# Cross-attention with split operands: three heads per contraction of 97 rows, the maximum in the same pass, values placed by transfer, a new order of the steps

**Profile.** How to read it: one execution, slowest core, us unless ns; L and a number is a source line. 1 busy time by engine, 2 the same in 40 slices (tenths; PEclk the granted TensorE clock), 3 DMA queues, 4 the chain that set the end, 5 groups by cost and what they waited for, 6 DMA issues and landing times.

```text
span 235.3 us, 5481 instructions
## 1 busy us (share of the span) xinstructions
PE 192.2 (82%) x1794; PEld 110.8 (47%) x1794; DVE 161.0 (68%) x374; ACT 178.7 (76%) x319; POOL 119.3 (51%) x118
## 2 busy tenths in 40 slices
PE   0597969977360397999999999999999859799984
PEld 0152445452110144556656655666565545376663
DVE  2669658595971058987777777777878999749242
ACT  6777999667191289879999999989999916887840
POOL 2107339977930077546677666657776974100000
PEclk9996799979655589999999999999999997999999
DMA  7991005382687912431434243232300000011213
GB/s 144 311 388 23 1 19 190 98 303 62 177 291 228 332 27 70 130 92 50 133 88 124 79 128 89 75 106 83 99 1 1 3 3 0 0 47 46 89 53 128
DMA packets 39465, 25.38 MB, mean 108 GB/s; under 512 B 6270, under 2 KB 38936, under 8 KB 39448
## 3 DMA queue, kind: packets, MB, share of 16 engines
q1 hardware_dynamic: 39124, 24.94, 34.6%
q10 hardware_dynamic: 324, 0.22, 0.4%
HBM read 16.63 MB, written 8.39 MB: 106 GB/s over the span
## 4 chain that ended last, share of the span: by engine, by line
PE 47%; ACT 16%; DVE 12%; SPq 11%; DMA 5%; issue 4%; POOL 3%; ACTq 1%; DVEq 0%
PE ps L1044 10%; PE ps L1078 6%; PE ps L1029 6%; PE ps L1101 5%; PE ps L1176 5%; PE ps L1050 5%; SPq L282 3%; ACT qk L458 3%; SPq L273 3%; ACT trig_or_ffn L627 3%; PE ps L1164 3%; PE ps L1092 2%; SPq L264 2%; DMA qk_scr<-kst 2%; ACT xln_or_v L485 2%
## 5 line engine op out<-in xcount | busy, mean ns | idle before, releaser
L421 POOL TENSOR_TENSOR proj_or_probs<-ctx_or_p,proj_or_probs 128x512 f16<-128x512 f32 x64 | 73.3, 1176 | 48.7 <-ACT proj_or_probs L553 48.7
L808 DVE TENSOR_REDUCE nmax<-ps 128x8 f32<-128x512 f32 x64 | 41.2, 686 | 21.4 <-PE ps L1029 21.0
L541 ACT ACTIVATE ctx_or_p<-ps 128x512 f32<-128x512 f32 x64 | 36.0, 589 | 17.0 <-PE ps L1050 16.8
L553 ACT ACTIVATE proj_or_probs<-ctx_or_p 128x512 f16<-128x512 f32 x64 | 39.7, 624 | 0.9
L1050 PE MATMUL ps<-mgrp,pick 128*64 128x512 f16 x128 | 22.8, 395 | 11.1 <-DMA mgrp<-mrow 11.1
L384 POOL TENSOR_TENSOR rot_or_w<-prod_or_out 128x512 f32<-128x512 f32 x16 | 23.0, 1456 | 11.6 <-DVE prod_or_out L768 11.3
L1078 PE MATMUL ps<-xln_or_v,proj_or_probs 128*128 128x36 f16 x768 | 24.3, 178 | 4.1 <-POOL proj_or_probs L421 3.5
L1078 PEld LDWEIGHTS ps<-xln_or_v,proj_or_probs 128*128 128x128 f16 x768 | 23.0, 96 | 8.9 <-issue 4.7
L1029 PE MATMUL ps<-qk,qst 128*64 128x512 f16 x128 | 22.0, 415 | 5.5 <-DVE nmax L808 5.3
L1044 PE MATMUL ps<-qk,kst 128*64 128x512 f16 x128 | 25.9, 402 | 0.3 <-ACT ctx_or_p L541 0.3
L1044 PE MATMUL ps<-qk,ksw 128*64 128x512 f16 x128 | 25.5, 395 | 0.0
(11 more groups left out here) (138 smaller groups left out, 328.7 us busy)
## 6 DMA issues: line engine op xcount, KB each, us to landing
qk<-qk_scr SPq DMA_DIRECT2D x128, 32.0 KB, 1.8
qk_scr<-hl_or_h SPq DMA_DIRECT2D x4, 512.0 KB, 3.8
qst<-qk_scr SPq DMA_DIRECT2D x8, 256.0 KB, 3.0
kst<-qk_scr SPq DMA_DIRECT2D x8, 256.0 KB, 2.9
ksw<-ksw_scr SPq DMA_DIRECT2D x8, 256.0 KB, 3.4
out_y<-prod_or_out SPq DMA_DIRECT2D x8, 256.0 KB, 2.1
x_sb<-in_x SPq DMA_DIRECT2D x1, 1536.0 KB, 9.5
w2f<-in_w SPq DMA_DIRECT2D x1, 1024.0 KB, 10.4
```

Of the source, the lines that this page charges most:

```text
L421: nc.gpsimd.tensor_tensor(p_lo[:, ph % 2, cols], p32[:, g, :], p_hi[:, ph % 2, cols], ALU.subtract).then_inc(plo_ok, 1)
L541: nc.scalar.activation(p32[:, g, :], ps[:, 2 + g % 2, :], ACT.Exp, scale=SM_SCALE).then_inc(exp_ok, 1)
L553: nc.scalar.activation(p_hi[:, ph % 2, 512 * g:512 * g + 512], p32[:, g, :], ACT.Copy).then_inc(phi_ok, 1)
L808: V.tensor_reduce(nmax[:, ph % 2, HG * g:HG * g + HG], ps[:, g % 2, :].rearrange("p (h k) -> p h k", k=SEQ), AX.X, ALU.max, negate=True).t ...
```

**Old kernel.**

| what | before |
|---|---|
| time, median of 3 runs (lowest to highest) | 236.26 us (236.11 to 239.07) |
| the profiled execution: its time, its span | 237.1 us, 235.3 us |
| busy over the span: PE, DVE, ACT, POOL | 192.2, 161.0, 178.7, 119.3 us |
| 72 to 84 us: PE, DVE, ACT, POOL busy; granted clock | 3.64, 0.00, 2.75, 1.34 us of 12; 0.50 |
| 132 to 144 us: PE, DVE, ACT, POOL busy; granted clock | 12.00, 8.99, 11.02, 8.63 us of 12; 1.00 |
| share of the DMA engines, 72 to 84 and 132 to 144 us | 0.80, 0.36 |
| ScalarE per step: four copies of values, mean of one | 0.451 us (high half), 0.431 us (low half) |
| ScalarE per step: copy of the maximum, copy of the outputs | 0.250 us, 0.366 us |

**Task.**

```python
q = (layernorm(x) @ Wq).reshape(b, n, 32, 8)          # x: (32, 64, 256)
k, v = split(ctx @ Wkv, 2)                            # ctx: (32, 64, 128)
q, k = rope(q, pos), rope(k, pos)
w = softmax(einsum('bqhd,bkhd->bhqk', q, k) / sqrt(8))
x = x + einsum('bhqk,bkhd->bqhd', w, v).reshape(b, n, 256) @ Wout + bout
# feed-forward: 4-bit weights and activations (round, clip), 256 -> 1024 -> 256
h = quant(layernorm(x), s1) @ quant(W1).T + quant(b1)
x = x + quant(relu(h), s2) @ quant(W2).T + quant(b2)
```

**Change tried.** Every head now has 32 rows (high and low halves of one side against high and low and swapped halves of the other), three heads stand on 96 rows, and row 97 holds the negated maximum against ones. One pass over these rows replaces the three, and the pass for the maximum uses 96 rows. A bank of 512 columns holds eight heads, so each pass is cut into pieces of one to three heads. The scratch store writes the query halves twice, and the loads move 32 rows per head. Values with their column of ones come to the block layout by transfer, two steps at once. The logits run two steps behind the maximum, the order of work in a step is new on TensorE, ScalarE and VectorE, the first two maximum rows are sent from ScalarE's queue, and w1 and w2 are loaded later and rounded in the first four steps. Cut to its core:

```diff
+ROWS = 4 * HD
+TRIPLES = -(-HEADS // 3)
+SHARE = [min(TRIPLES, HEADS - j * TRIPLES) for j in range(3)]
+KROWS = 3 * ROWS
+SLOT_HEAD = [TRIPLES * j + g for g in range(TRIPLES) for j in range(3)][:HEADS]
...
+    v_all = sb("v_all", [P, TILES, 2, HEADS, VC], f16)
+    qk = sb("qk", [P, 2, 2, HEADS, CHUNK], f16)
+    k_st0 = sb("k_st0", [P, TRIPLES * CHUNK], f16)
+    q_st0 = sb("q_st0", [P, TRIPLES * CHUNK], f16)
...
+    def max_row_of(j):
+        return qk[KROWS:KROWS + 1, j // 2, 0, :, (j % 2) * P:(j % 2) * P + P]
+
+    def pieces(bank):
+        slots = range(bank * HG, bank * HG + HG)
+        for g in sorted({slot // 3 for slot in slots}):
+            mine = [slot for slot in slots if slot // 3 == g]
+            yield g, slice(mine[0], mine[-1] + 1), slice((mine[0] - bank * HG) * SEQ, (mine[-1] + 1 - bank * HG) * SEQ)
 
...
+            def diagonal(kind, w, j, tok0, b, done):
+                heads = slice(TRIPLES * j, TRIPLES * j + SHARE[j])
+                sp.dma_start(qk[ROWS * j:ROWS * j + ROWS, b, kind, j::3, :],
+                             qk_scr[w, heads].rearrange("h r t -> r h t")[:, :, ds(tok0, CHUNK)]).then_inc(done, 16)
+
+            def stationary(dst, w, j, tok0, b, done):
+                heads = slice(TRIPLES * j, TRIPLES * j + SHARE[j])
+                sp.dma_start(dst[b][ROWS * j:ROWS * j + ROWS, 0:SHARE[j], :],
+                             qk_scr[w, heads].rearrange("h r t -> r h t")[:, :, ds(tok0, CHUNK)]).then_inc(done, 16)
+
+            def load_max_k(tok0, b):
+                for j in range(3):
+                    diagonal(1, 1, j, tok0, b, ld_max[b])
+
+            def load_max_q(tok0, b):
+                for j in range(3):
+                    stationary(q_st, 0, j, tok0, b, ld_max[b])
+
+            def load_main(tok0, b):
+                for j in range(3):
+                    diagonal(0, 0, j, tok0, b, ld_main[b])
+                for j in range(3):
+                    stationary(k_st, 1, j, tok0, b, ld_main[b])
+
+            def load_v(tile0, b):
+                for s in range(2):
+                    rows = slice(64 * s, 64 * s + 64)
+                    sp.dma_start(vmov[rows, b, :, :, s, :].rearrange("p u i n -> p (u i) n"),
+                                 v_all[rows, ds(tile0, 2), :, :, :].rearrange("p u i h c -> p (u i) (h c)")
+                                 ).then_inc(ld_v[b], 16)
...
             store_scratch(0)
             sp.wait_ge(scr_ok[0], STORES)
             sp.wait_ge(zeros_ok, 2)
-            load_max_operands(0, 0)
+            load_max_k(0, 0)
+            load_max_q(0, 0)
             store_scratch(1)
+            sp.wait_ge(zeros_ok, 4)
+            load_main(0, 0)
+            store_scratch(2)
+            sp.wait_ge(zeros_ok, 6)
+            load_max_k(CHUNK, 1)
+            load_max_q(CHUNK, 1)
+            store_scratch(3)
+            sp.wait_ge(v_clear, 1)
+            sp.wait_ge(v_ones, 2)
+            sp.wait_ge(vhi_ok, NWIDE)
+            sp.wait_ge(vlo_ok, NWIDE)
+            load_v(0, 0)
+            sp.wait_ge(zeros_ok, 8)
+            load_main(CHUNK, 1)
+            sp.wait_ge(prod_half, 4 * NWIDE)
+            sp.dma_start(w1f.rearrange("p (k n) -> p k n", k=KD),
+                         t["w1"].rearrange("(k p) n -> p k n", p=P)).then_inc(ld_wf, 16)
             sp.wait_ge(scr_ok[1], STORES)
-            sp.wait_ge(zeros_ok, 4)
-            load_main_operands(0, 0)
-            sp.wait_ge(zeros_ok, 6)
-            load_max_operands(CHUNK, 1)
-            store_scratch(2)
-            sp.wait_ge(zeros_ok, 8)
-            load_main_operands(CHUNK, 1)
-            store_scratch(3)
+            sp.wait_ge(scr_ok[2], STORES)
+            sp.wait_ge(scr_ok[3], STORES)
+            sp.dma_start(w2f.rearrange("p (k n) -> p k n", k=FT),
...
-                if isinstance(it, int) and it == 0 and j == 0:
-                    sp.wait_ge(rows_ok, 8)
                 sp.wait_ge(m_sb, 4 * it + j + 1)
-                sp.dma_start(mgrp[0:P:32, j % 2, :, :], mrow[:, j % 2, :]).then_inc(m_row, 16)
+                sp.dma_start(max_row_of(j), mrow[:, j % 2, :]).then_inc(m_row[j % 2], 16)
...
+                first = isinstance(it, int) and it == 0
+                tok0 = it * 4 * P
+                if not first:
+                    max_row(it, 0)
+                    load_max_q(tok0 + CHUNK, 1)
+                    load_v(it * 4, 0)
+                    max_row(it, 1)
+                    load_main(tok0 + CHUNK, 1)
                 if not last:
-                    load_max_operands(it * 4 * P + 2 * CHUNK, 0)
+                    load_max_k(tok0 + 2 * CHUNK, 0)
                 max_row(it, 2)
...
                 if not last:
-                    load_main_operands(it * 4 * P + 2 * CHUNK, 0)
+                    load_max_q(tok0 + 2 * CHUNK, 0)
+                load_v(it * 4 + 2, 1)
                 max_row(it, 3)
                 if not last:
-                    load_max_operands(it * 4 * P + 3 * CHUNK, 1)
+                    load_main(tok0 + 2 * CHUNK, 0)
+                    load_max_k(tok0 + 3 * CHUNK, 1)
...
+            sp.wait_ge(m_sb, 2)
             loads(0, False)
-
...
-            def v_copy(it, j):
-
-                        last = nc.scalar.activation(dst, src, ACT.Copy)
-                last.then_inc(vm_ok, 1)
...
-                nc.scalar.activation(mrow[:, ph % 2, :], ps[0:HEADS, 6, 256:384], ACT.Copy).then_inc(m_sb, 1)
+                    act.wait_ge(m_row[ph % 2], 16 * (2 * it + ph // 2))
+                nc.scalar.activation(mrow[:, ph % 2, :], ps[0:HEADS, 7, 256:384], ACT.Copy).then_inc(m_sb, 1)
+                if isinstance(it, int) and p < 2:
+                    act.wait_ge(m_sb, p + 1)
+                    act.dma_start(max_row_of(ph), mrow[:, ph % 2, :]).then_inc(m_row[ph % 2], 16)
...
             def step(it, j):
-                l, m, tail = lagged(it, j, 1), lagged(it, j, 3), isinstance(it, int) and it == TAIL
+                l, m, o = (lagged(it, j, lag) for lag in (2, 1, 3))
                 if l:
-                    v_copy(*l)
-                    exps(*l, (0, 1))
+                    exps(*l, (0,))
                     high_probs(*l, (0,))
                 if m:
-                    oT_copy(*m)
+                    max_copy(*m)
                 if l:
-                    high_probs(*l, (1,))
-                    exps(*l, (2,))
-                if not tail:
-                    max_copy(it, j)
-                if l:
-                    high_probs(*l, (2,))
-                    exps(*l, (3,))
-                    high_probs(*l, (3,))
-                if isinstance(it, int) and it == 0 and j == 0:
+                    for g in range(1, GROUPS):
+                        exps(*l, (g,))
+                        high_probs(*l, (g,))
+                if o:
+                    oT_copy(*o)
+                if isinstance(it, int) and it == 0 and j == 3:
                     weight_round()
...
+                if not tail:
+                    reduces(it, j, (0, 1))
+                if n:
+                    normalise(*n)
                 if tail and j == 1:
                     norm2_factors(0)
...
                 if not tail:
-                    reduces(it, j, (0, 1))
-                if (l := lagged(it, j, 4)):
-                    residual(*l)
+                    reduces(it, j, (2,))
+                if r:
+                    residual(*r)
                 if not tail:
-                    reduces(it, j, (2, 3))
+                    reduces(it, j, (3,))
+                if r:
...
                 if isinstance(it, int) and it == 0:
                     if j == 0:
+                        weight_max(0)
+                    if j == 1:
+                        weight_scale(0)
+                        weight_round()
+                        weight_clip(0)
+                        weight_max(1)
+                    if j == 2:
                         weight_scale(1)
-                        weight_clip(1)
...
-                    if j == 2:
-                        weight_max(0)
                     if j == 3:
-                        weight_scale(0)
                         biases()
-                if (m := lagged(it, j, 4)):
-                    dve.wait_ge(x1_ok, 4 * m[0] + m[1] + 1)
-                    row_stats(4 * m[0] + m[1])
+                        weight_clip(1)
...
-                if j == 0:
-                    weight_round()
-                    weight_clip(0)
...
+                for tr, slots, cols in pieces(g):
                     for s in range(2):
                         c = (ph % 2) * P + s * SEQ
-                        ins = T.matmul(ps[64 * s:64 * s + 64, g % 2, :], qst[:, b, g, c:c + SEQ],
-                                       qk[:, b, GROUPS + g, :, c:c + SEQ], start=True, stop=True)
-                    ins.then_inc(s_ps, 1)
...
                     pe.wait_ge(ld_main[b], MAIN_LOADS * (it + 1))
-                    if not (isinstance(it, int) and GROUPS * p + g < 2):
```

(127 more changed lines are left out.)

175 lines of the change are left out of this document (72 added, 103 removed).

**Effect.** Change in run time: +13.5%.

The changed kernel takes 268.45 us (267.83 to 270.14) against 236.19 us beside it: a ratio of 1.135, 95% interval 1.129 to 1.141. I had forecast a gain, to 220 us. The profiled execution took 267.83 us, its span is 265.9 us.

A forecast was written before the change was run, and what follows sets the result against it. Steady attention was taken as bound by TensorE, with the other engines limiting the gain. Eleven steps gaining 12 us and the end gaining 4, the start level, gave 236.3 - 16 = 220 us, 211 to 230 in 8 cases of 10.

The forecast's parts named there:

- The start, forecast level: Start of the kernel: both kernels stand level near 105 us, at the start of step 5, no gain booked.
- the 11.12 us wait for the first maximum row: Start: TensorE idles 11.12 us behind other transfers; the change sends that row from ScalarE's queue; gain not booked.
- the wait for w1: Start: VectorE's step 1 waits for w1, requested last, about 70 us, then rounds it; a reason to book no gain.
- The step, forecast at 5.7 us: Steady attention: 5.7 us a step with handovers, 1.1 less than 6.76; eleven steps gain 12 us.
- The arithmetic of the engines: Steady step: TensorE needs about 5.4 us, ScalarE about 5.5 with its two small copies, GpSimd 4.64.
- the strongest way to no gain: Next operands' loads land late, steps stay near 6.7 us, w1's wait pushes first steps back 4 us: 237 us.
- The gain that was forecast: Steady attention: 1.1 us less a step, 12 us over eleven steps.
- twice the bytes: Loads of the next operands: twice the bytes, asked for only after a maximum row, so they may land late.
- The drain, forecast 4 us shorter: End: w1's rounding, 2.08 us and a little less, leaves VectorE's chain, one softmax step is added; 4 us gained.
- The extra softmax step: End: one more softmax step runs on VectorE's chain, set against w1's rounding leaving it; no size of its own.

**Why the prediction was wrong.**

**The start, forecast level, is 25.8 us late.** This is the main cause of the longer time: the span grew by 30.6 us. The prediction had VectorE's step 1 wait for w1, "requested last, about 70 us", set that wait against the 11.12 us wait for the first maximum row that the change removes, and put both kernels level near 105 us, at the start of step 5. Step 5's output projection starts at 130.12 us, against 105.83 before. The term that failed is the wait for w1: it is 21.42 us, because w1 is requested at 82.71 us and VectorE can start on it only at 90.73. The prediction had priced neither the bytes ahead of that request nor the time that an issue takes beside them. The start now stores each query half twice and loads 32 rows per head; the DMA share is 1.13 to 1.15 from 60 to 84 us, and SyncE needs 0.91 us for each of the 30 issues that stand right before w1, where three loads at 48.71 us took 1.38 us together. At that earlier pace the 30 would take 14 us and w1 would be requested near 69 us, an estimate from these rows that leaves out any wait for the data to be stored.

With only VectorE's work on the weights moved behind later steps, the output projection of step 4 came at 112.39 us instead of 123.91, with 10.16 us of the wait left. In a kernel with half of the loop's operand rows, this move and later GpSimd fills together brought step 4 forward by 16.4 us and the time from 259.36 to 249.00 us.

**One VectorE instruction of 0.23 us took 4.61 us.** GpSimd's two fills of the column of ones ran beside it, from 4.41 us on. The prediction had no term for the new fills. With them put later the instruction took 0.23 us and step 4's projection came 4.3 us earlier. The Trainium skill, SBUF — State Buffer, SBUF: two separate sides, says that a VectorE instruction in a two-port mode and a GpSimd instruction exclude each other for the whole instruction. The trace agrees in so far as the instruction, begun at 4.47 us, ended at 9.08, when the fills had ended (9.01); that it ran in such a mode no row shows.

**The step, forecast at 5.7 us, is 7.4.** The arithmetic of the engines was right: with the queries asked for early, undisturbed steps took 5.52 us, against 6.76 before. What the prediction had as the strongest way to no gain came true, and beyond the 6.7 us that it gave for it: every second step waits for queries that are asked for only behind a maximum row. Asking for the queries earlier made the row late (273.24 us); sending the row from another queue as well left it at 4.45 to 6.81 us on the chain (270.02 us). So a small transfer is slow beside the loads whichever queue sends it.

The volume of the loads has a part in it. With half of the loop's operand rows a pair of steps fell from 14.87 to 13.98 us, and with the same half on other partitions to 13.42, against 13.74 before (one trace each). So most of the loop's loss against the kernel before goes with the bytes and where they land. The gain that was forecast doesn't come back with them: two undisturbed steps would take 11.04 us, TensorE's waits for transfers from 130 to 190 us fell only from 7.8 to 7.5 us at half the bytes, and the queries that it waits for still landed in 2.84 us, against 3.25 to 3.91. That is what one would see if the maximum row, the issues and the landing, one behind the other, cost a time of their own. Queries asked for early together with half the rows, which would part the two, weren't run.

The prediction had estimated twice the bytes, but not that a packet would take 41 ns instead of 26. The waits also go with a lower clock: TensorE idled from 192 to 193.8 us, its granted clock was 0.50 (1.2 GHz) from 194 to 200 us, and the four products of an output projection there took 2.08 us instead of 1.13 at a granted clock of 1.00.

**The drain, forecast 4 us shorter, is 0.9 shorter.** w1's rounding did leave it. With the rounding put back in the kernel of half the rows, the stretch from step 14 to the first feed-forward matmul took 7.5 us longer, 4.05 of it the work on w1 itself. The extra softmax step that the prediction had charged may have taken the rest of the gain back; that wasn't measured.

Of 30.6 us in the span, 25.8 are lost ahead of step 4 and 5.7 in the next ten steps. Later work on the weights and later fills give 16 us of the 25.8. The remaining 10 stand against the 10.44 us that VectorE then still waits for w1; a kernel without that wait wasn't run. What of the loop's loss is volume and what is the partitions written to stays open, and so does what keeps a step from its 5.52 us once the bytes are halved.

**What to carry to other kernels.**

When a pass is saved by widening the contraction, price the operands: rows per head times heads, in packets, against the DMA share of the stretch where they arrive, and look at the start first, where stores and first loads fall together. Count the issues ahead of a request too: here 30 of them put w1's request at 82.71 us. Put no wait for a bulk load into the program of an engine whose next work others need; a late load there stops all of them, however short the work behind it. Where two transfers stand one behind the other in each step, changing their order only changed who waits, and halving their bytes took 0.89 us of the 3.83 us by which a pair was longer than two undisturbed steps.

**What was not expected of the hardware.**

- A packet of mostly 512 bytes took 25.7 ns in the loop of the kernel before and 40.9 in the kernel after. With half of the operand rows, 16 per head, written to the first partitions of each block of 32, it took 49.1 ns; with one of three blocks written to its other 16 partitions, 41.4.
- A transfer of 8 KB took 4.45 to 6.81 us on the chain beside the loads even on another engine's queue.
- An issue on SyncE took 0.91 us on the mean of 30 from 55.32 to 82.71 us, with the DMA share at 1.13 from 60 us on, against 0.46 us for three loads at 48.71 us.
- Two GpSimd fills of one element in nine stretched a VectorE instruction from 0.23 to 4.61 us.
